# Attention's weighted sum: one 32x128 tile per head pair instead of two 32x64 tiles, and its copies split by head

## The diff under test

The weighted sum of a head pair in one 32-row block is one product with a 32x128 stationary tile (both heads' values) and 64 moving columns (both heads' probabilities). Of its result, 128 partitions by 64 columns, partitions 0 to 63 are used in the first 32 columns and 64 to 127 in the second 32; the other two quarters are left unread. The sum isn't split in two any more: it stands before the second projection. ScalarE copies the first head's 64 partitions from all four banks and VectorE the second head's; ScalarE's copy stands before the copies of the second projection.

```diff
-            def weigh(m, half):
-
-                if half == 0:
-                    pe.wait_ge(probs, m + 1)
-
-                    pe.wait_ge(s_free, min(m + 2, T))
-                    pe.wait_ge(ring_free, item[f"v{m}.1"] + 1)
-                for hp in range(4 * half, 4 * half + 4):
+            def weigh(m):
+
+                pe.wait_ge(probs, m + 1)
+
+                pe.wait_ge(s_free, min(m + 2, T))
+                pe.wait_ge(ring_free, item[f"v{m}.1"] + 1)
+                for hp in range(HP):
                     for q in range(4):
                         rows = slice(QB * q, QB * q + QB)
-                        for z in range(2):
-                            hd = 2 * hp + z
-                            last = pe.matmul(ps[DH * z:DH * z + DH, 2 + q, 256 + QB * hp:256 + QB * hp + QB],
-                                             v[rows, m % GL, hd * DH:(hd + 1) * DH], pt[rows, m % 2, hd, :],
-                                             start=True, stop=True)
-                if half == 1:
-                    last.then_inc(pv_full, 1)
+                        last = pe.matmul(ps[:, 2 + q, 2 * QB * hp:2 * QB * hp + 2 * QB],
+                                         v[rows, m % GL, 2 * hp * DH:(2 * hp + 2) * DH],
+                                         pt[rows, m % 2, 2 * hp:2 * hp + 2, :], start=True, stop=True)
+                last.then_inc(pv_full, 1)
 
             def output(m):
                 pe.wait_ge(ld_wo, 16)
@@ -668,10 +664,9 @@
                     context_values(1)
                 if n == 15:
                     context_values(3)
-                weigh(n, 0)
+                weigh(n)
                 if n + 5 < T:
                     project(n + 5, pair_of(n + 5)[1:])
-                weigh(n, 1)
                 if n + GL < T:
                     values(n + GL)
                 if n == 12:
@@ -966,10 +961,11 @@
                 dve.transpose(pt[:, m % 2, :, :].rearrange("p h k -> p (h k)"),
                               pc[:, m % 2, :, :].rearrange("p h k -> p (h k)")).then_inc(probs, 1)
 
-            def context_high(m):
+            def context_second(m):
                 dve.wait_ge(pv_full, m + 1)
-                dve.tensor_copy(ctxT[:, :, 2 * QB:4 * QB].rearrange("p h (q n) -> p q h n", q=2),
-                                ps[:, 4:6, 256:512].rearrange("p q (h n) -> p q h n", h=HP)).then_inc(ctx_dve, 1)
+                dve.tensor_copy(ctxT[DH:P, :, :].rearrange("p h (q n) -> p q h n", q=4),
+                                ps[DH:P, 2:6, :].rearrange("p q (h z n) -> p q h z n", h=HP, z=2)[:, :, :, 1, :]
+                                ).then_inc(ctx_dve, 1)
 
             def residual(n):
                 dve.wait_ge(o_full, n + 1)
@@ -1048,7 +1044,7 @@
                 if n + 1 < T:
                     divide(n + 1)
                     turn_blocks(n + 1)
-                context_high(n)
+                context_second(n)
                 if n in (1, 5):
                     normalise_in((n + 7) // 4)
                 if n < 8:
@@ -1383,9 +1379,9 @@
                 act.wait_ge(ld_w[i // 2], 32)
                 act.activation(w_hi[:, cols], wqkv[:, cols], ACT.Copy).then_inc(w_hi_ready, 1)
 
-            def keep_heads(chunk):
+            def keep_heads(chunk, pairs):
                 sg = chunk // GL
-                for hp in pair_of(chunk):
+                for hp in pairs:
                     act.activation(qT[sg % 2][:, hp, :], filled(f"q{sg}.{hp}"), ACT.Copy).then_inc(ring_free, 1)
                     bank = filled(f"k{sg}.{hp}")
                     act.activation(keys(sg, hp)[0:DH, 0, :], bank[0:DH, :], ACT.Copy)
@@ -1404,10 +1400,11 @@
                 act.activation(pc[:, m % 2, :, :], sc[:, m % 2, :, :], ACT.Exp, scale=float(DH) ** -0.5
                                ).then_inc(exped, 1)
 
-            def context_low(m):
+            def context_first(m):
                 act.wait_ge(pv_full, m + 1)
-                act.activation(ctxT[:, :, 0:2 * QB].rearrange("p h (q n) -> p q h n", q=2),
-                               ps[:, 2:4, 256:512].rearrange("p q (h n) -> p q h n", h=HP), ACT.Copy).then_inc(ctx_act, 1)
+                act.activation(ctxT[0:DH, :, :].rearrange("p h (q n) -> p q h n", q=4),
+                               ps[0:DH, 2:6, :].rearrange("p q (h z n) -> p q h z n", h=HP, z=2)[:, :, :, 0, :], ACT.Copy
+                               ).then_inc(ctx_act, 1)
 
             def keep_weights():
                 bank = filled("w0")
@@ -1442,13 +1439,13 @@
             turned(0)
             round_turned(0)
             for chunk in range(4):
-                keep_heads(chunk)
+                keep_heads(chunk, pair_of(chunk))
             exponent(0)
             turned(1)
             round_turned(1)
             for m in range(GL):
                 keep_values(m)
-            keep_heads(4)
+            keep_heads(4, pair_of(4))
             act.wait_ge(q_scale, 1)
             for n in range(T):
                 if n in (2, 6):
@@ -1457,7 +1454,7 @@
                 if n + 1 < T:
                     exponent(n + 1)
                 if n + 5 < T:
-                    keep_heads(n + 5)
+                    keep_heads(n + 5, pair_of(n + 5)[:1])
                 if n == 11:
                     keep_weights()
                 if n == 12:
@@ -1471,7 +1468,9 @@
                     keep_context_values(1)
                 if n == 15:
                     keep_context_values(3)
-                context_low(n)
+                context_first(n)
+                if n + 5 < T:
+                    keep_heads(n + 5, pair_of(n + 5)[1:])
                 if n + GL < T:
                     keep_values(n + GL)
                 if n == 12:
```

## What the kernel has to compute

```python
ln_out = (inputs_q - mu) * jax.lax.rsqrt(var + LN_EPS) * ln_scale + ln_bias
qkv = jnp.einsum('sbh,htk->stbk', ln_out, qkv_kernel)
...
logits = jnp.einsum('qbhd,kbhd->bhqk', q, k) * scale
logits = jnp.where(causal[None, None], logits, jnp.asarray(NEG_INF, logits.dtype))
attn = jax.nn.softmax(logits, axis=-1)
ctx = jnp.einsum('bhqk,kbhd->qbhd', attn, v).reshape(s, b, NUM_HEADS * HEAD_DIM)
return jnp.einsum('sbk,kh->sbh', ctx, out_kernel)
```

## Where the time went without the edit

| what | before |
|---|---|
| median of 3 timed executions | 504.52 us (504.4 to 506.17) |
| the profiled execution's own time | 504.44 us |
| its span in the profile | 502.5 us |
| TensorE matmul / weight load busy | 416.4 us (83%) / 324.9 us (65%) |
| VectorE busy | 327.5 us (65%) |
| ScalarE busy | 223.9 us (45%) |
| GpSimd busy | 140.2 us (28%) |
| chain that ended last | TensorE 45%, VectorE 20%, GpSimd 16%, ScalarE 7%, issue 7% |

### Profiler output for the unedited kernel

How to read it: one execution, slowest core, us unless ns; L and a number is a source line. 1 busy time by engine, 2 the same in 40 slices (tenths; PEclk the granted TensorE clock), 3 DMA queues, 4 the chain that set the end, 5 groups by cost and what they waited for, 6 DMA issues and landing times.

```text
span 502.5 us, 12916 instructions
## 1 busy us (share of the span) xinstructions
PE 416.4 (83%) x5141; PEld 324.9 (65%) x5153; DVE 327.5 (65%) x1040; ACT 223.9 (45%) x523; POOL 140.2 (28%) x173
## 2 busy tenths in 40 slices
PE   4769999999999997799999999975775999889200
PEld 1447787887887783577777777744334999788200
DVE  5545776676798947568898898988883342223154
ACT  3778766666645332455665666431200323322001
POOL 4559100000030001000000000141047777777641
PEclk9999999999999997999999999997657999988755
DMA  6750000000000300000000000001102344431162
GB/s 186 197 168 3 3 4 4 3 3 4 3 5 5 79 10 1 1 1 0 3 1 0 0 0 1 0 2 42 42 12 47 92 99 120 106 94 54 52 167 84
DMA packets 27265, 21.29 MB, mean 42 GB/s; under 512 B 3014, under 2 KB 23628, under 8 KB 27212
## 3 DMA queue, kind: packets, MB, share of 16 engines
q1 hardware_dynamic: 21964, 14.24, 10.0%
q0 software_dynamic: 2560, 5.25, 4.1%
q10 hardware_dynamic: 2688, 1.05, 0.9%
HBM read 13.71 MB, written 6.82 MB: 41 GB/s over the span
## 4 chain that ended last, share of the span: by engine, by line
PE 45%; DVE 20%; POOL 16%; issue 7%; ACT 7%; DMA 3%; SPq 1%; ACTq 0%; DVEq 0%; POOLq 0%
POOL pool_x L456 8%; POOL results L467 8%; PE ps L749 5%; PE ps L750 5%; PE ps L589 4%; PE ps L720 4%; PE ps L517 4%; PE ps L731 3%; PE ps L576 3%; PE ps L519 3%; PE ps L518 3%; PE ps L560 3%; DMA xg<-results 2%; PE ps L787 1%; DVE hot_lo L1273 1%
## 5 line engine op out<-in xcount | busy, mean ns | idle before, releaser
L1575 ACT ACTIVATE hT<-ps 128x640 f32<-128x640 f32 x32 | 22.6, 705 | 76.5 <-PE ps L519 76.2
L456 POOL DMA_INDIRECT pool_x<-x_rows,t_src x40 | 40.2, 1006 | 17.8 <-issue 11.9
L467 POOL DMA_INDIRECT results<-pool_a,t_dst x40 | 39.1, 978 | 12.2 <-issue 12.2
L435 POOL TENSOR_TENSOR wqkv<-wqkv,pool_x 128x256 f32<-128x256 f32 x7 | 5.0, 723 | 132.6 <-DVE wqkv L1133 132.6
L859 PE MATMUL ps<-cpr,hT 128*128 128x128 f32 x280 | 36.0, 293 | 4.8 <-DVE pool_a L1321 4.8
L749 PE MATMUL ps<-w_ih,pool_k 128*128 128x384 f32 x96 | 38.8, 486 | 1.3 <-ACT pool_k L1516 0.7
L750 PE MATMUL ps<-w_hh,pool_a 128*128 128x384 f32 x96 | 38.8, 486 | 0.0
L859 PEld LDWEIGHTS ps<-cpr,hT 128*128 128x128 f32 x280 | 35.0, 208 | 5.6 <-DVE pool_a L1321 5.6
L589 PE MATMUL ps<-wo,ctxT 128*128 128x128 f32 x256 | 32.6, 280 | 0.7 <-DVE ctxT L971 0.7
L498 PE MATMUL ps<-ones_b 128*128 128x512 bf16 x86 | 27.6, 487 | 5.8 <-DMA xg<-in_x 5.8
L517 PE MATMUL ps<-lnT_hi,w_hi 128*128 128x512 f32 x64 | 28.4, 444 | 3.9 <-DVE lnT_lo L933 1.7
(11 more groups left out here) (267 smaller groups left out, 1065.2 us busy)
## 6 DMA issues: line engine op xcount, KB each, us to landing
results<-zeros SPq DMA_DIRECT2D x4, 512.0 KB, 4.6
cfc<-in_L_ffn_c_fc SPq DMA_DIRECT2D x8, 256.0 KB, 2.8
cpr<-in_L_ffn_c_proj SPq DMA_DIRECT2D x8, 256.0 KB, 3.8
wqkv<-in_L_attn_qkv_kernel SPq DMA_DIRECT2D x6, 256.0 KB, 4.1
xg<-in_x SPq DMA_DIRECT2D x16, 64.0 KB, 2.7
x_rows<-pool_v SPq DMA_DIRECT2D x2, 512.0 KB, 3.2
xg<-results SPq DMA_DIRECT2D x4, 256.0 KB, 5.8
ctx_t<-results ACTq DMA_DIRECT2D x4, 256.0 KB, 6.3
```

The lines of the kernel that those rows point to most:

```text
L456: pool.indirect_dma_start(xe[:, c, :], None, x2_rows[:, :], bass.IndirectOffsetOnAxis(t_src[:, c:c + 1], 0)).then_inc(ld_xe[e], 16)
L467: pool.indirect_dma_start(results[:, :], bass.IndirectOffsetOnAxis(t_dst[:, c:c + 1], 0), eo[:, r, j, :], None).then_inc(returned[r], 16)
L1575: act.activation(hT[:, r, f, :].rearrange("p (b n) -> p b n", b=2), ps[:, b0:b0 + 2, 0:CAP // 2], ACT.Gelu).then_inc(gelu_done, 1)
```

## Expected

Attention's chain was taken to run over TensorE to about 134 us, then VectorE. Terms 0.2 + 3.2 - 1.3 - 0.4 + 0.2 = +1.9, plus some 1 us for imperfectly overlapping loads, gave 507.3 us, range 501 to 513.

## Measured

The edit cost 1.6% of the run time.

| what | before | changed |
|---|---|---|
| median of 4 timed executions | 504.46 us (504.26 to 506.17) | 513.10 us (512.94 to 513.33) |
| ratio to before, 95% interval | 1 | 1.0158 (1.0119 to 1.0198) |
| the profiled execution's own time / span | 504.44 / 502.5 us | 512.94 / 510.7 us |
| TensorE matmul busy | 416.4 us | 424.7 us |
| VectorE busy | 327.5 us | 337.5 us |

What follows compares the result with a forecast made beforehand.

Steps and rivals of the forecast that it cites:

- 3.2 and 0.2: VectorE's copies out of PSUM in attention: six after 134 us add 3.2 us, the last copy adds 0.2.
- ten groups at 0.17: TensorE's weighted sum in attention: 1.75 us with start-up instead of 1.58, so 0.17 more per group.
- loads that overlap less than fully: TensorE's weight loads in the weighted sum: some 1 us more in all, because row groups overlap less than fully.
- ten groups at 0.15: TensorE in attention: joining the sum's halves saves one change of shape, some 0.15 us by estimate.
- The weight load sets the new tile's pace: TensorE's weighted sum: four parallel row groups, each sixteen 128-column loads at 107 ns, 1.71 us, with start-up 1.75.
- the rival that loads hide and the sum takes 1.03 us: TensorE's weighted sum: row-group loads hide, ten groups gain 0.7 us, kernel about 500 us; chance of faster 0.21.
- TensorE's groups end where they did, within 1 us: Attention up to about 134 us: TensorE's ten groups, about 9.1 us each, end as before, within 1 us.
- The wait before VectorE's copy vanishes once: Entering the VectorE stretch: the 1.29 us wait before the copy vanishes, as the unsplit sum ends before the second projection.
- The copies behind 134 us, six times 0.53 us: VectorE's chain after 134 us: copies go from 512 to 1024 elements per partition, 0.53 us each for six, +3.2 us.
- The first groups gain 0.4 us: First groups of attention: they lose about 0.4 us of waits for ScalarE's copy, by estimate.

## Looking back

### Why the forecast had the direction and missed the size

507.3 us were forecast, 2.8 more than before, with a range up to 513; measured were 513.10, 8.64 us above the median before (a ratio of 1.0158, about 8.0 us). The main cause is VectorE's copy by head, 64 partitions x 1024 elements in place of 128 x 512. With the new tiles and the new order kept and only the old copies put back, the kernel stood at 1.0003 times the kernel before, against 1.0158 for the whole change. The long copies are thus worth a factor of 1.0158 / 1.0003 = 1.0155, about 7.8 us (by the intervals of the two ratios, give or take some 2.5 us). With VectorE's copy alone cut to half its elements, and ScalarE's left long, it stood at 1.0031: it is VectorE's copy that costs. The other two parts nearly cancel: the order alone (sum in one piece, ScalarE's copy earlier) measured 0.9885, some 5.8 us faster, and the new tiles on top of it 1.0003 / 0.9885 = 1.0119, about 6 us slower.

Set beside the forecast, each part was too small: 3.4 us forecast for the copies (3.2 and 0.2), against 7.8; 2.7 for the tiles (ten groups at 0.17 and 1 us for loads that overlap less than fully), against 6; and -3.2 for the order (ten groups at 0.15, the 1.3 us of the wait and 0.4 in the first groups), against -5.8. The direction was forecast for the right reason, that the longer copy outweighs the rest. That the error stayed near 5 us is luck: what was missing for the tiles and for the order nearly cancels.

**The weight load sets the new tile's pace: right, a little small.** The forecast took sixteen loads of 128 columns per row group at 107 ns, with the four row groups side by side, 1.75 us with start-up. Measured were 1.95 us, 1950 / 16 = 122 ns per load of a row group. Halving the moving columns left the sum at 1.92 us, which rules them out as the limit and leaves the load, and the rival that loads hide and the sum takes 1.03 us is refuted. The Trainium skill ("TensorE: Matmul & The Clock Gate", section "LDWEIGHTS (loading the stationary operand)") says that columns and not rows price a load. Its formula is about columns / 1.2 ns, by which 128 columns take an estimated 107 ns. The 128-row loads of the output product agree (16 in 1.71 us before the change); those of 32 rows, four row groups side by side, came at 122 ns.

**TensorE's groups end where they did, within 1 us: just missed, and so near only by two errors that cancel.** A group went from 9.14 to 9.30 us; from the scores of group 2 to those of group 10 the changed kernel fell 1.18 us further behind the kernel before. Behind that stand -0.35 us a group for the order (8.79 us with the order alone, forecast as 0.15) and +0.51 us for the tiles (9.30 - 8.79, forecast as 0.17); over the eight groups the traces have -2.14 and +3.32 us. Part of the order's gain is that the sum of old tiles in one piece takes 1.42 us where its two halves take 1.58.

**The wait before VectorE's copy vanishes once: right.** 1.3 us were forecast for the wait of VectorE's copy for the sum, gained once where the chain leaves TensorE. The changed kernel's lag behind the kernel before fell from 2.16 us at the scores of group 10 to 1.04 at VectorE's copy of group 9, by 1.12. The kernel with the order alone was 2.43 us ahead of the kernel before at the scores of group 10 and 3.70 at the copy of that group, so 1.27 more.

**The copies behind 134 us, six times 0.53 us: the step that failed.** The forecast scaled the copy by its elements alone. From the copy of group 9 to the start of the output product of group 14, the last but one, the lag grew by 5.97 - 1.04 = 4.93 us instead of 3.2, by 0.93 from the copy of group 11 to that of group 12. With half the elements per partition, but still 64 partitions that start at 64, VectorE's stretch from the transpose in front of the copy to the mask, the next read of PSUM behind it, was 3.65 us, with 128 partitions x 512 elements 3.25 and in the changed kernel 4.17. So each copy costs 0.52 us for elements, as forecast (0.53), and 0.40 for overlap that is lost: a copy of 128 partitions starts 0.64 us after the start of the transpose, which takes 0.71, the copy of 64 only 0.74 to 0.75 after it, and the instruction behind it and the next read of PSUM start late too. Whether the start at partition 64 or the count of 64 partitions does it, no run here tells apart. The Trainium skill ("VectorE: DVE Perf Modes", section "Two Vector instructions with no wait between them") has a model in which the start decides: an instruction whose input or output starts in another group of 32 partitions than the last one in the same memory starts only when all earlier ones have finished. By that rule the copy, its successor and the next reader of PSUM are all held, and the trace agrees on all three: with equal elements they start 0.11, 0.15 and 0.14 us later. From the copy of group 12 to that of group 13 the chain went over TensorE instead, by way of the longer sum, and the lag grew by 0.93 there too.

**The clock: a step that was missing.** Ahead of the last but one output product TensorE waited 2.72 us for VectorE's copy (0.74 before; 1.71 with the old copies put back, where the clock stayed at 1.00), the granted clock then fell to 0.50, the half-rate level of 1.2 GHz, and the output product took 2.64 us and not 2.02. Twelve filler matmuls in that gap kept it at 1.00 and cut the stretch between the last two output products from 8.00 to 6.42 us, so the fall costs 1.58 us in these traces. Before, the stretch was 5.35 us; the remaining 1.07 us are the longer sum (1.95 against 1.42) and the last copy, which the transposes beside it no longer cover.

**The first groups gain 0.4 us: no gain.** From the scores of group 1 to those of group 2 it was 8.32 us before and 8.38 after, where 0.4 less was forecast. With new tiles and order and the old copies it was 7.86, which would let the order gain 0.46 and the longer copy take 0.52 back. But the kernel with the filler matmuls, put in far behind this place, has 8.66, so neither size is shown.

In the profile 0.92 us of lag stand ahead of all this, 0.83 of them from a fall of the clock at the scores of group 0 (1.93 us against 1.10). The fall came and went between kernels that are the same up to there, so it isn't put down to the change; how much of the timed medians it holds is open.

The long copies alone, with old tiles and old order, measured 1.0156. There they also lengthened TensorE's groups to 9.38 us, because ScalarE's ended right ahead of the next scores. In the changed kernel, whose copies come earlier, no group of that stage waits for them: a group takes 9.30 us with the long copies and with the old ones.

### What to carry to other kernels

Price a change of tile shape with the copies that its result needs: here the copies cost 1.55%, because VectorE, which made one of them, was on the chain in the last third of attention. Splitting the copies out of PSUM by partitions instead of by columns took VectorE's from 0.65 to 1.23 us and ScalarE's from 0.60 to 1.02, and VectorE's copy of the upper 64 partitions lost its overlap with its neighbours besides. Test the parts of a compound change one by one: the order alone gave a kernel at 0.9885 of the time.

### What the hardware showed that I had not expected

- A VectorE copy from PSUM of 64 partitions x 512 elements took 0.69 us, 128 x 512 took 0.65 to 0.69, and 64 x 1024 took 1.23 us. With 64 partitions from 64 on, the stretch from the instruction ahead of the copy to the second behind it was 0.40 us longer than with all 128.
- Four row groups of 128-column f32 loads run side by side, at 122 ns per load in each; 32x64 tiles in one piece took 1.42 us for 128 instructions, 11.1 ns each, in the same kernel stage.
- The granted clock fell after a TensorE gap of 2.72 us in the changed kernel and after 1.77 us with VectorE's copy cut to two banks, but not after 1.71 us with the old copies. Nor does the length of the gap tell how much the fall costs: the output product behind it took 2.64 us in the changed kernel, but 3.56 us after 2.75 us with half the moving columns, and 3.57 us after the 1.77. What decides it, no run here shows.
